# The fifth chunk's second product in fp32 in the second feed-forward stage too

### What does this kernel compute?

```python
x_mixed = _mix(x, mix_kernel)
h = jnp.einsum('bsd,pdm->bspm', x_mixed, W1) + b1
stacked_paths = jnp.einsum('bspm,pmd->bspd', h, W2) + b2
scores = jnp.tanh(x_mixed @ Wo1 + bo1) @ Wo2 + bo2
idx = jnp.argmax(scores, axis=-1)
weights = jax.nn.one_hot(idx, P, dtype=stacked_paths.dtype)
collapsed = jnp.einsum('bspd,bsp->bsd', stacked_paths, weights)
return _layernorm(x + collapsed, gamma, beta)
...
x = x + 0.5 * _L0_ffn_ref(_layernorm(x), ...)
x = x + _L0_attn_ref(_layernorm(x), ...)
x = x + 0.5 * _L0_ffn_ref(_layernorm(x), ...)
```

### Which lines change?

`whole(ph, c)` is true for the fifth chunk in both stages, where it was true in the first alone. So in the second stage `masked_high(t, 2)` and `masked_low(t, 2)` are not issued, and `path(t, 4)` issues 4 fp32 matmuls of 128x256 instead of 12 in fp16. The count of split groups per tile becomes two in both stages.

```diff
         def whole(ph, c):
 
-            return ph == 0 and c == LAST
+            return c == LAST
 
         def groups_before(ph, t):
 
-            return t * (len(GROUPS) - 1) if ph == 0 else NTT * (len(GROUPS) - 1) + t * len(GROUPS)
+            return use(ph, t) * (len(GROUPS) - 1)
```

### Where does the old version spend its time?

How to read it: one execution, slowest core, us unless ns; L and a number is a source line. 1 busy time by engine, 2 the same in 40 slices (tenths; PEclk the granted TensorE clock), 3 DMA queues, 4 the chain that set the end, 5 groups by cost and what they waited for, 6 DMA issues and landing times.

```text
span 1490.6 us, 25905 instructions
## 1 busy us (share of the span) xinstructions
PE 1354.3 (91%) x7636; PEld 781.1 (52%) x7636; DVE 1176.9 (79%) x2343; ACT 935.8 (63%) x1749; POOL 322.5 (22%) x359
## 2 busy tenths in 40 slices
PE   3999999958999999998968999999998959999994
PEld 2567776634455454544434455454544435666663
DVE  5999998766777777778867778777778857999986
ACT  5666766265566767665755566767666766777752
POOL 2255544430101000000040101000000023555422
PEclk9999999979999999999979999999999959999998
DMA  5143433210010000103010011000103021343221
GB/s 154 50 122 107 118 104 93 87 57 1 29 44 30 14 28 1 44 0 114 1 45 1 29 44 34 9 28 1 44 0 114 0 73 42 100 117 106 90 78 57
DMA packets 86994, 82.26 MB, mean 55 GB/s; under 512 B 8539, under 2 KB 86884, under 8 KB 86884
## 3 DMA queue, kind: packets, MB, share of 16 engines
q1 hardware_dynamic: 86884, 80.91, 18.3%
HBM read 55.43 MB, written 25.46 MB: 54 GB/s over the span
## 4 chain that ended last, share of the span: by engine, by line
PE 65%; DVE 15%; issue 10%; ACT 6%; POOL 2%; DMA 1%; DVEq 0%; ACTq 0%; POOLq 0%; SPq 0%
PE PS L1407 57%; PE PS L1602 3%; PE PS L1415 2%; DVE R L795 2%; DVE R L840 2%; DVE R L780 1%; DVE R L973 1%; DVE R L846 1%; DVE st L711 1%; DVE R L803 1%; ACT R L1257 1%; PE PS L1476 1%; ACT R L1294 1%; PE PS L1503 1%; ACT R L1298 1%
## 5 line engine op out<-in xcount | busy, mean ns | idle before, releaser
L1407 PE MATMUL PS<-R 128*128 128x512 f16 (+3 forms) x3456 | 713.7, 361 | 29.2 <-DVE R L973 19.4
L1407 PEld LDWEIGHTS PS<-R 128*128 128x128 f16 (+1 forms) x3456 | 325.6, 98 | 394.6 <-DVE R L973 35.4
L973 DVE TENSOR_TENSOR R<-R 128x512 f16<-128x512 f32 (+3 forms) x288 | 188.5, 655 | 112.5 <-ACT R L1298 111.1
L1285 ACT ACTIVATE R<-PS 128x512 f32 (+5 forms) x288 | 160.1, 558 | 165.1 <-PE PS L1407 164.6
L1407 PE MATMUL PS<-w_hi,R 128*128 128x256 f16 x1152 | 212.0, 274 | 9.7 <-DVE R L786 8.6
L1294 ACT ACTIVATE R<-R 128x512 f32 (+4 forms) x288 | 169.5, 589 | 51.0 <-DVE R L967 49.5
L1407 PE MATMUL PS<-R,w_hi 128*128 128x512 f16 x640 | 197.1, 390 | 4.4 <-DVE R L780 4.4
L967 DVE TENSOR_TENSOR R<-R,max_row 128x512 f32 (+4 forms) x288 | 187.0, 650 | 7.4 <-ACT max_row L1331 7.4
L1298 ACT ACTIVATE R<-R 128x512 f16<-128x512 f32 (+3 forms) x288 | 171.1, 594 | 26.4
L545 POOL TENSOR_SCALAR veps<-mv 128x4 f32<-128x4 f32 x48 | 13.4, 279 | 804.1 <-DVE mv L718 661.3
L961 DVE TENSOR_TENSOR run_max<-run_max,R 128x512 f32<-128x512 f32 (+3 forms) x272 | 173.9, 639 | 9.3 <-DVE run_max L961 1.7
(11 more groups left out here) (116 smaller groups left out, 1644.7 us busy)
## 6 DMA issues: line engine op xcount, KB each, us to landing
R<-x_scratch SPq DMA_DIRECT2D x48, 512.0 KB, 4.6
x_scratch<-R SPq DMA_DIRECT2D x32, 512.0 KB, 3.1
R<-oh_scratch SPq DMA_DIRECT2D x32, 320.0 KB
R<-in_L_attn_x SPq DMA_DIRECT2D x16, 512.0 KB, 5.0
R<-oh_scratch SPq DMA_DIRECT2D x32, 256.0 KB
out<-R SPq DMA_DIRECT2D x16, 512.0 KB, 3.1
R<-in_L_ffn_W SPq DMA_DIRECT2D x2, 288.0 KB
R<-in_L_ffn_W SPq DMA_DIRECT2D x1, 512.0 KB
```

The costliest lines, as they stand in the source:

```text
L973: v.tensor_tensor(p_lo[:, i * TT + lo:(i + 1) * TT], pf[:, (i % 2) * TT + lo:(i % 2 + 1) * TT], p_hi[:, i * TT + lo:(i + 1) * TT], ALU.sub ...
L1285: a.activation(cols(ring, ring_m + i * TT + lo, TT - lo), ps_s[:, i, lo:], ACT.Abs, scale=1.0 / (QS * XS * D ** 0.5)).then_inc(abs_done, 1)
L1407: ins = t_.matmul(dst, w, xx, start=start and n == 0, stop=stop and n == last, skip_group_check=skip)
```

### How long did it take before?

| | |
|---|---|
| median of 3 runs | 1492.32 us (1491.56 to 1492.96) |
| profiled execution's own time | 1492.41 us |
| its span | 1490.6 us |
| PE busy | 1354.3 us (91%) |
| DVE busy | 1176.9 us (79%) |
| ACT busy | 935.8 us (63%) |
| 1288.85 to 1304.28 us: PE, DVE, ACT busy | 15.31, 14.63, 11.45 us of 15.43 us |
| granted TensorE clock in that stretch | 1.00 |

### What happened to the run time?

About level: a run takes 0.42% less time than it did.

The kernel after takes 1485.37 us (median of 6 runs, 1484.84 to 1488.01), the kernel before 1491.96 us beside it (6 runs, 1491.01 to 1493.11): ratio 0.9958, 95% interval 0.9946 to 0.9971, which is 4 to 8 us shorter. It is a gain clear of the noise, and outside the range that was forecast. The profiled execution took 1485.08 us, its span 1483.3 us, 7.3 us less than before.

The account below looks back on a forecast made before the run. The prediction took TensorE and VectorE to share the limit in the second feed-forward stage. Its terms, +1.5 us (full and first two turns), -2.1 us (last turns) and -0.3 us (ramp), gave about -0.9 us: 1491.4 us, range 1489.0 to 1494.6 us.

Parts of the forecast that it names:

- a trade that cancels: Whole kernel: added TensorE time and VectorE savings nearly balance, about -0.9 us; chance 0.75 of staying within 0.2%.
- the last turns: Second stage, turns 11 to 14: VectorE sets the pace, so the missing subtraction gains 0.45 to 0.6 us each, together -2.1 us.
- the work saved on ScalarE: Second stage: about 0.6 us a turn less on ScalarE, taken to be off the path.
- the full turns: Second stage, nine turns: TensorE alone sets the turn, 15.55 us instead of 15.44, +1.0 us in all.
- the ramp into the second stage: The lead-in to the second feed-forward stage: may gain 0.3 us.
- TensorE's 0.28 us wait for VectorE: Full turns, ahead of the first chunk's second product: VectorE's relief removes this idle time of about 0.28 us.
- The first two turns: Start of the second stage: TensorE already bounds these turns, so they cost about +0.5 us together.
- The price of the product: Fifth chunk on TensorE: fp32 takes 1.73 us instead of 1.31 us in fp16, +0.42 us a tile.

### Why was the prediction wrong?

The forecast was a trade that cancels, 0.9 us shorter, 1491.4 us. The kernel took 1485.37 us against 1491.96 us, 6.6 us shorter. Most of the difference lies at the start of the second stage, where the forecast gave 0.3 us and the fp32 form in tile 0 alone gave 4.2 us; the rest lies in the last turns, forecast at 2.1 us and measured alone at 4.0 us.

**The main cause, missed: the forecast took the work saved on ScalarE to be off the path everywhere.** In the full turns it is (11.45 us busy in a turn of 15.43 us), but in the last turn of the ramp into the second stage what stands in its program order is on the path. There its high half of tile 0's fifth chunk waited 1.69 us for VectorE, and held up the copy and the tanh behind it, so that TensorE's router waited 2.45 us; without it, 0.77 us. With the fp32 form in tile 0 alone the kernel was 4.2 us shorter (ratio 0.9972, 0.9961 to 0.9983); with that one high half put back, unread, it was back at the time of before (0.9996, 0.9987 to 1.0005) and the wait at 2.45 us. The forecast gave the whole ramp 0.3 us. The page "PSUM — Partial Sum Buffer" of the Trainium skill, section "Engine vs sequencer instructions", states that the queues of ScalarE, VectorE and GpSimdE are strictly first in, first out. The trace agrees: the copy's inputs had been there while the high half waited, and it started right behind it.

**TensorE's clock, left out.** The sum took the full level everywhere. From the router of turn -1, the last turn of the ramp, to the first read of the accumulators the kernel before took 31.1 us in one trace and 30.3 us in the other, the kernel after 27.7 us and the one with tile 0 alone 27.6 us. That is 2.6 to 3.6 us less, where the shorter wait less the dearer product gives 1.68 - 0.42 = 1.3 us; the rest is time at half speed, 1.2 GHz for 2.4 GHz. In the three other kernels without the relief in tile 0 that stretch took 30.5 to 33.5 us, and in the kernel with tile 0's high half put back 33.9 us. In the turn of tile 0 the granted clock was 0.83 to 0.90 in five of the six traces with the 2.45 us wait ahead of it and 1.00 in the sixth, and it was 1.00 in both traces with the wait of 0.77 us. The page "TensorE: Matmul & The Clock Gate" of the Trainium skill, section "What's actually happening", states that the gate's default state is the low one, that activity releases it, and that the number of slow matmuls varies between runs of one kernel. The traces agree on the variation: two profiles of the kernel before have their low stretches in different turns, tile 0's in one and turn 14 in the other.

**The full turns: right in eight of the nine.** Forecast 15.44 to 15.55 us a turn; measured 15.43 to 15.44 and 15.55 us, +0.91 us in eight turns. That TensorE's 0.28 us wait for VectorE would go held too: the first matmul behind it starts 0.50 us behind the one ahead of it before, and 0.21 us after. With tiles 1 to 10 alone in fp32 the kernel took 0.4 us more (-1.2 to +2.1), which fits. A turn counted as full, turn 10, had no input statistics on VectorE and was 15.17 us before, so it cost 0.38 us instead of 0.11. The first two turns were forecast at +0.5 us and gave -0.2 us: +0.42 us in tile 0's, but -0.62 us up to the second read of the accumulators (16.17 to 15.55 us), for which VectorE had been late before. The price of the product was right: 1.73 us for 1.31 us. The page "FP8 and Floating Point Precision" of the Trainium skill, section "TensorE Precision Notes", states that true fp32 goes through the array in 4 passes; the trace agrees, as 1.73 us for 4 products is 0.43 us each, four times the 0.109 us between starts of fp16 ones of the same size.

**The last turns: right in kind, too small.** Forecast -2.1 us in turns 11 to 14; the two traces show -1.58 us (15.17, 15.17, 14.92, 14.49 against 15.19, 14.67, 14.43, 13.88 us): turn 11, forecast at -0.45 us, gave nothing, and the other three came within 0.12 us. But timed alone, the fp32 form in tiles 11 to 15 gave 4.0 us (2.7 to 5.5). The forecast had VectorE set the pace of these turns; it was busy 10.23 of the 14.49 us of turn 14 and waited 4.3 us for TensorE. The path goes through both: from VectorE's read to TensorE's products, and back to VectorE, which then ran without a gap from 1465.43 us to its next read at 1470.55 us, with the subtraction in it. So a fall of TensorE's clock lengthens the turn too, and the forecast had no term for that.

In turn 14 of the kernel before TensorE waits 2.6 us for VectorE's read of the accumulators, and the clock then falls in some executions: 16.17 us for 14.49 us in its second profile, and 16.1 to 16.2 us in the traces of all three kernels that left these last tiles as they were, so in four of five profiles. In the kernel after the wait is 1.6 us, and neither its trace nor that of the last tiles alone has the fall. With the fp32 form in the last tiles and both halves written all the same the gain was gone (ratio 0.9998, 0.9988 to 1.0007): it hangs on the work taken off VectorE and ScalarE together. That it is VectorE's is read from the trace, where the subtraction stands in the gapless stretch and ScalarE is busy 4.34 us of turn 14; no run took off one alone. In this kernel with both halves written, TensorE's wait was 2.2 us and the one trace shows no fall, so the share of the fall in the 4.0 us stays open.

**The sum.** By the traces, the 4.3 us from turn -1 on and the 1.7 us of the fall in turn 14, which the first trace of the kernel before happens to lack, make 6.0 us of the 6.6 us. Measured by parts: -4.2 (tile 0), +0.4 (tiles 1 to 10), -4.0 (tiles 11 to 15), together -7.8 us, against 6.6 us between the medians for the whole change (4 to 8 by the ratio's interval). The intervals of the parts, over 1.3 us to each side, cover the difference. What stays open is how often each low stretch comes in either kernel: eight profiles show that it varies, not with what chance.

### What carries over to other kernels?

An engine with much idle time can still be on the path in the first and last turns of a stage, through what stands behind one waiting instruction in its order; look at the ramp turn by turn, not only at the repeating turn. Where two engines alternate as the limit, cost each stretch by itself, and time the parts alone. A wait of some microseconds on TensorE costs more than its length where the clock falls behind it (here 1.7 us more behind a wait of 2.45 us in one trace), so a change that shortens one can be worth more than the wait, and one profile may not show the fall.

### What did the runs show of the hardware?

One instruction of 0.63 us on an engine that is 63% busy was worth about 3.6 us of the whole (ratios 0.9996 and 0.9972 of 1493 us): 1.7 us of wait, and time at the low clock around it. And identical work, up to the start of the last product of attention, reached 1188.7 to 1192.8 us of the span in eight traces: 4 us apart, with nothing changed ahead of it. A difference of 3 us between two single traces says nothing until it is found where in the kernel it arises.
